# A relational layer in a four-layer graph kernel: records ordered by source block, and gathers in place of scatters with addition

## What was changed

The relational layer is prepared while other stages run. Relation rows are gathered by type for all 208 groups and stored to HBM (28 groups while source degrees are counted, 84 while the dense matrix is built, 72 in the first dense pass, 8 in each of the next three). In the first dense pass the place of each edge among those of its source block (100 nodes) is counted, by products with triangular matrices between the pieces of the dense pass. In the later four passes a record of 68 floats per edge (64 of the relation row, weight, source within the block, target) is scattered to its place, 52 groups to a pass, without addition; each source block starts at a tile of its own, so there are 1792 tiles instead of 1664, the rest filled with zeros. The relational layer then reads the records in order, gathers the target's row for each, and two products per tile with a weighted one-hot of the source sum 128 edges into 64 x 100 values, which VectorE adds into an accumulator in SBUF; the sums are turned back to nodes at the end. The eight tables and their clearing go; clearing the records takes 16 DMAs. A wait of VectorE for these loads before the chunks are prepared goes as well.

```diff
+REC = 68
+PLACED = 52
+RELATED = (28, 84, 72, 8, 8, 8)
...
 def count_src(nc, k):
...
+        @block.gpsimd
+        def _(pool):
+            for s in range(2):
+                pool.dma_start(k.related[s, :, :], k.types_i[:, 0:U * 64].bitcast(F32)).then_inc(k.related_out[s], 16)
+            gather_relations(nc, k, pool, 0, k.types_i, k.related_ring[0])
...
+            for j in range(6):
+                sp.dma_start(k.record_fill[j, :, :, :], k.zero_rows.unsqueeze(1).to_broadcast([P, 14, 8 * REC])).then_inc(k.late_loaded, 16)
+            sp.wait_ge(side_stored, 64)
...
 def prepare_chunks(nc, k):
...
-            dve.wait_ge(k.late_loaded, 16 * k.late_loads)
...
 def build_adjacency(nc, k):
...
+        @block.gpsimd
+        def _(pool):
+            gather_relations(nc, k, pool, 1, k.types_i, k.related_ring[0])
...
+def gather_relations(nc, k, pool, stage, types, ring):
+
+    first, count = sum(RELATED[0:stage]), RELATED[stage]
+    fetched, out, copied = k.related_in, k.related_out, k.related_step
+    at = 0 if types.shape[1] < k.groups * U else first
+
+    def fetch(i, s, n):
+        pool.wait_ge(out[s], 16 * (first // 2 + i + 1))
+        pool.sem_inc(k.paced, 1)
+        nc.gpsimd.tensor_copy(k.related_at[:, s, :], types[:, bass.ds((at + 2 * i + s) * U, U)]).then_inc(copied, 1)
+        pool.wait_ge(copied, first + 2 * i + s + 1)
+        pool.sem_inc(k.paced, 1)
+        for u in range(U):
+            nc.gpsimd.indirect_dma_start(ring[:, s, u, :], None, k.rel_embed, bass.IndirectOffsetOnAxis(k.related_at[:, s, u:u + 1], 0)).then_inc(fetched[s], 16)
+
+    def store(i, s):
+        pool.wait_ge(fetched[s], 16 * U * (first // 2 + i + 1))
+        pool.sem_inc(k.paced, 1)
+        pool.dma_start(k.related[bass.ds(first + 2 * i + s, 1), :, :].rearrange("a p c -> (a p) c"), ring[:, s, :, :].rearrange("p u f -> p (u f)")).then_inc(out[s], 16)
+
+    fetch(0, 0, 0)
+    fetch(0, 1, 0)
+    store(0, 0)
+    with pool.Fori(1, count // 2) as i:
+        fetch(i, 0, 0)
+        store(i - 1, 1)
+        fetch(i, 1, 0)
+        store(i, 0)
+    store(count // 2 - 1, 1)
+    for s in range(2):
+        pool.wait_ge(out[s], 16 * ((first + count) // 2 + 1))
...
-def sum_dense(nc, k):
+def sum_dense(nc, k, side):
...
+            if ranks:
+                ranks.load(act)
+                ranks.store(act)
+            if places:
+                places.load(act)
+                places.fill_all(act)
+
+        @block.gpsimd
+        def _(pool):
+            if ranks:
+                pool.wait_ge(ranks.loaded, 32)
+                gather_relations(nc, k, pool, 2, k.r_types, k.related_ring[1])
+            if places:
+                places.scatter_all(pool)
...
             def add(n, i, o):
+                if ranks:
+                    ranks.select(dve, n)
+                if places:
+                    places.select(dve, n)
...
             def pair(i, o):
...
                     ins.then_inc(used[slot], 1)
+                    if ranks:
+                        ranks.count(pe, i, piece)
...
+def rank_records(nc, k):
...
+    def select(dve, n):
+        for j in range(EACH):
+            g = n * EACH + j
+            mine = k.r_hot[:, j % 2, :, :, :]
+            dve.wait_ge(after, g + 1)
+            dve.sem_inc(k.paced, 1)
+            nc.vector.tensor_tensor(mine, alike(k.r_col, NB), each(k.r_hi[:, bass.ds(g * U, U)], NB), ALU.is_equal).then_inc(hot, 1)
+            dve.wait_ge(before, g + 1)
+            dve.wait_ge(hot, g + 1)
+            dve.wait_ge(step, g + 1)
+            nc.vector.tensor_tensor(k.r_product.rearrange("p (a c) -> p a c", a=2), flat(mine), tables, ALU.mult).then_inc(read, 1)
+            dve.wait_ge(read, g + 1)
+            nc.vector.tensor_reduce(k.r_rank[:, bass.ds(g * U, U)].rearrange("p (c o) -> p c o", o=2),
+                                    k.r_product.rearrange("p (c n o) -> p c o n", n=NB, o=2), AX.X, ALU.add).then_inc(step, 1)
...
+    def count(pe, n, piece):
+        if 0 < piece <= EACH:
+            g = n * EACH + piece - 1
+            mine = flat(k.r_hot[:, (piece - 1) % 2, :, :, :])
+            pe.wait_ge(read, g + 1)
+            pe.sem_inc(k.paced, 1)
+            for a in range(2):
+                ins = nc.tensor.matmul(k.ps[:, 2 + a, 0:4 * NB], k.r_not, mine[:, a, :], start=False, stop=False, skip_group_check=True)
+            ins.then_inc(after, 1)
+        if piece < EACH:
+            g = n * EACH + piece
+            mine = flat(k.r_hot[:, piece % 2, :, :, :])
+            pe.wait_ge(hot, g + 1)
+            pe.sem_inc(k.paced, 1)
+            for a in range(2):
+                ins = nc.tensor.matmul(k.ps[:, 2 + a, 0:4 * NB], k.r_tri, mine[:, a, :], start=False, stop=False, skip_group_check=True)
+            ins.then_inc(before, 1)
...
+def place_records(nc, k, side):
...
+    def fill_all(act):
+        def fill(i, s):
+            act.wait_ge(out[s], 16 * U * (ROUNDS * (side - 1) + i) + 16)
+            act.sem_inc(k.paced, 1)
+            act.dma_start(k.q_record[:, s, :, 0:64], k.related[bass.ds(first + SLOTS * i + s, 1), :, :].rearrange("a p (u f) -> (a p) u f", u=U)).then_inc(record_in[s], 16)
+            at = bass.ds((SLOTS * i + s) * U, U)
+            nc.scalar.copy(k.q_record[:, s, :, 64], k.wgt[:, bass.ds((first + SLOTS * i + s) * U, U)]).then_inc(record_in[s], 1)
+            nc.scalar.copy(k.q_record[:, s, :, 65], k.q_lo[:, at]).then_inc(record_in[s], 1)
+            nc.scalar.copy(k.q_record[:, s, :, 66], k.q_dst[:, at]).then_inc(record_in[s], 1)
+
+        act.wait_ge(made, 2)
+        with act.Fori(0, ROUNDS) as i:
+            for s in range(SLOTS):
+                fill(i, s)
...
+    def select(dve, n):
+        for s in range(SLOTS):
+            g = SLOTS * n + s
+            hi, rank = k.q_hi[:, bass.ds(g * U, U)], k.q_rank[:, bass.ds(g * U, U)]
+            dve.wait_ge(step, 6 * g + 1)
+            dve.wait_ge(out[s], 16 * U * (ROUNDS * (side - 1) + n) + 16)
+            dve.sem_inc(k.paced, 1)
+            nc.vector.tensor_tensor(k.q_hot, alike(k.q_col, NB), each(hi, NB), ALU.is_equal).then_inc(step, 1)
+            dve.wait_ge(step, 6 * g + 2)
+            nc.vector.tensor_tensor(k.q_product, k.q_hot.rearrange("p c n o -> p (c n o)"), k.q_off, ALU.mult).then_inc(step, 1)
+            nc.vector.scalar_tensor_tensor(k.q_extra, hi, 200.0, k.q_dummy, ALU.is_gt, ALU.mult).then_inc(step, 1)
+            dve.wait_ge(step, 6 * g + 4)
+            nc.vector.tensor_reduce(k.q_slot.rearrange("p (c o) -> p c o", o=2), k.q_product.rearrange("p (c n o) -> p c o n", n=NB, o=2),
+                                    AX.X, ALU.add).then_inc(step, 1)
+            nc.vector.tensor_tensor(k.q_extra, k.q_extra, rank, ALU.add).then_inc(step, 1)
+            dve.wait_ge(step, 6 * g + 6)
+            nc.vector.tensor_tensor(k.q_index[:, s, :], k.q_slot, k.q_extra, ALU.add).then_inc(step, 1)
+            dve.wait_ge(step, 6 * g + 7)
+            dve.sem_inc(slotted, 1)
+
+    def scatter_all(pool):
+        pool.wait_ge(loaded, 96)
+        if side == 1:
+            for s in range(SLOTS):
+                pool.dma_start(k.record[k.tiles_sorted * P + U * P + s:k.tiles_sorted * P + U * P + s + 1, 0:64], k.zeros[0:1, :]).then_inc(out[s], 16)
+        if side + 2 < len(RELATED):
+            gather_relations(nc, k, pool, side + 2, k.q_types, k.related_ring[2])
+
+        with pool.Fori(0, ROUNDS) as i:
+            for s in range(SLOTS):
+                pool.wait_ge(record_in[s], 19 * i + 19)
+                pool.wait_ge(slotted, SLOTS * i + s + 1)
+                pool.sem_inc(k.paced, 1)
+                for u in range(U):
+                    nc.gpsimd.indirect_dma_start(k.record[:, :], bass.IndirectOffsetOnAxis(k.q_index[:, s, u:u + 1], 0),
+                                                 k.q_record[:, s, u, :], None).then_inc(out[s], 16)
+        for s in range(SLOTS):
+            pool.wait_ge(out[s], 16 * U * ROUNDS * side + 16)
...
-def sum_by_dst(nc, k, from_table):
-
+def sum_by_dst(nc, k, from_table, side):
+
+    sum_dense(nc, k, side)
+    if side == 0:
+        offset_records(nc, k)
...
-def scatter_to_src(nc, k):
...
+def sum_by_src(nc, k):
...
+                    sp.dma_start(k.b_record[:, s, :, :], k.record_groups[bass.ds(SLOTS * r + s, 1), :, :, :].rearrange("a u p c -> (a p) u c")).then_inc(record_in[s], 16)
+        @block.scalar
+        def _(act):
+            with act.Fori(0, ROUNDS) as r:
+                for s in range(SLOTS):
+                    act.wait_ge(record_in[s], 16 * r + 16)
+                    nc.scalar.copy(k.b_index[:, s, :], k.b_record[:, s, :, 66]).then_inc(index[s], 1)
...
+            with pool.Fori(0, ROUNDS) as r:
...
+                    pool.wait_ge(index[s], r + 1)
+                    pool.sem_inc(k.paced, 1)
+                    for u in range(U):
+                        nc.gpsimd.indirect_dma_start(k.b_rows[:, s, u, :], None, k.table[0:k.n, :],
```

(197 more changed lines are left out.)

284 lines of the change are left out of this document (125 added, 159 removed).

## The program it belongs to

```python
n, e = 12500, 212500            # nodes, edges; 64 features; edges sorted by dst
h = relu(layernorm(x));  x = x + L0(h)      # normalised sum over edges
h = relu(layernorm(x));  x = x + L1(h)      # four graph convolutions
h = relu(layernorm(x))
msg = (h[dst] + rel_embed[edge_type]) * edge_weight[:, None]   # rel_embed: 500 x 64
x = x + segment_sum(msg, src, n)            # L2, the relational layer
h = relu(layernorm(x));  x = x + L3(h)      # message network over edges, then update
```

## Where the time went without the edit

| | |
|---|---|
| time, median of 3 runs | 12406.09 us (12400.22 to 12409.58) |
| profiled execution, its time and span | 12380.8 us, 12378.6 us |
| PE busy | 9863.1 us (80%) |
| DVE busy | 4215.6 us (34%) |
| ACT busy | 1661.5 us (13%) |
| POOL busy | 4476.3 us (36%) |
| indirect DMAs of the relational layer, POOL | 1664, 2737.5 us |
| indirect DMAs of the message layer, POOL | 1664, 1669.3 us |
| dense products, PE | 36000, 3930.1 us |

### Its profile

The page is one execution under the profiler, slowest core; times in us unless marked ns, Lnnn a source line. Parts: engine busy times, 40 slices in busy tenths (PEclk is TensorE's granted clock), DMA queues, the critical chain, the costliest instruction groups (busy, mean ns, idle before and its releaser), DMA issues. The chain is left out here.

```text
span 12378.6 us, 202663 instructions
## 1 busy us (share of the span) xinstructions
PE 9863.1 (80%) x79105; PEld 7587.5 (61%) x79105; DVE 4215.6 (34%) x5864; ACT 1661.5 (13%) x2557; POOL 4476.3 (36%) x3375
## 2 busy tenths in 40 slices
PE   5466399789989979979968888888888167777777
PEld 4344256455545646535658888888888156666666
DVE  7699700200010010020045555555555233333333
ACT  0277400100010010010011000000000011111112
POOL 0000000000000000000018888888888237777775
PEclk9855599899989989969965555555555568999988
DMA  8244466456556656646655555555555323333332
GB/s 150 89 199 193 140 197 199 138 173 196 179 159 197 197 158 199 195 129 196 198 128 120 121 121 121 121 120 118 119 120 121 92 88 119 120 119 119 120 118 88
DMA packets 1131366, 1792.56 MB, mean 145 GB/s; under 512 B 531408, under 2 KB 663882, under 8 KB 1125552
## 3 DMA queue, kind: packets, MB, share of 16 engines
q1 hardware_dynamic: 836617, 1618.86, 41.6%
q0 software_dynamic: 294320, 167.07, 9.8%
HBM read 1497.84 MB, written 317.49 MB: 147 GB/s over the span
## 5 line engine op out<-in xcount | busy, mean ns | idle before, releaser
L757 PE MATMUL ps<-tx 125*64 125x512 fp8e4 x36000 | 3930.1, 382 | 374.9 <-DMA tx<-pairs 295.1
L757 PEld LDWEIGHTS ps<-tx 125*64 125x64 bf16 x36000 | 2392.7, 111 | 1911.3 <-issue 427.7
L1549 POOL DMA_INDIRECT scattered<-work,tx x1664 | 2737.5, 1645 | 557.3 <-issue 491.9
L1605 PEld LDWEIGHTS ps<-rel_parts,acc 125*128 125x128 bf16 x19968 | 1667.4, 178 | 542.8 <-issue 306.2
L1605 PE MATMUL ps<-rel_parts,acc 125*128 125x64 bf16 x19968 | 1534.6, 248 | 508.4 <-DVE acc L1667 306.2
L1899 POOL DMA_INDIRECT tx<-u_table,idx_slot x1664 | 1669.3, 1003 | 682.7 <-issue 502.0
L638 POOL MEMSET acc<- 128x12800 f32 x3 | 32.3, 10764 | 5120.0 <-POOLq L1422 4872.2
L708 DVE SCALAR_TENSOR_TENSOR acc<-ps,acc 64x512 f32 x120 | 82.5, 687 | 3958.9 <-PE ps L757 3958.0
L1607 PE MATMUL ps<-tx 128*128 128x64 f32 x3328 | 1164.7, 452 | 0.0
L1953 PEld LDWEIGHTS ps<-tx 128*128 128x128 f32 x3328 | 862.1, 332 | 222.8 <-issue 188.8
L1607 PEld LDWEIGHTS ps<-tx 128*128 128x128 f32 x3328 | 948.9, 334 | 0.0
(11 more groups left out here) (238 smaller groups left out, 7763.4 us busy)
## 6 DMA issues: line engine op xcount, KB each, us to landing
tx<-pairs SPq DMA_DIRECT2D x1200, 640.0 KB, 4.0
tx<-dst_pad SPq DMA_DIRECT2D x208, 512.0 KB
tx<-src_pad SPq DMA_DIRECT2D x208, 512.0 KB
more<-type_pad SPq DMA_DIRECT2D x208, 512.0 KB
tx<-in_dst SPq DMA_DIRECT2D x207, 512.0 KB
pairs<-acc SPq DMA_DIRECT2D x13, 6400.0 KB, 16.8
pairs<-tx SPq DMA_DIRECT2D x12, 6400.0 KB, 16.8
tx<-pairs SPq DMA_DIRECT2D x100, 320.0 KB, 4.1
```

Source lines behind the costliest of these rows:

```text
L757: ins = nc.tensor.matmul(k.ps[64 * h:64 * h + 64, o, :], parts[:, part, at, :], k.pieces[slot][0:M, h, b, :], start=at + part == 0, stop=a ...
L1549: nc.gpsimd.indirect_dma_start(k.scattered[u][:, :], bass.IndirectOffsetOnAxis(k.s_idx[:, s, u:u + 1], 0), k.s_out[:, s, u, :], None, comp ...
L1605: nc.tensor.matmul(out, k.s_hot_type[:, o, c, :, u], k.rel_parts[:, c, 64 * q:64 * q + 64], start=c + q == 0, stop=False, skip_group_check ...
```

## Expected

The relational loop was taken as set by GpSimd, at 1792 gathers of 1.3 us, 2340 us. Savings of 1150 us and additions of 735 us turned 12406 us into near 12000 us, between 11600 and 12450; faster 0.78.

## Measured

The edit cost 4.1% of the run time.

The changed kernel takes 12917.17 us (median of four runs, 12909.81 to 12924.43) against 12403.15 us before: a ratio of 1.0414, with a 95% interval from 1.0396 to 1.0432. It is slower by 4%.

The account below looks back on a forecast made before the run.

Parts of the forecast that it names:

- The relational layer: Relational loop and table sum: gathers replace adding scatters, loop 3340 to 2340 us; 1000 us and 150 us less.
- turning the sums back: End of the relational layer: turning the accumulated sums back to nodes costs about 60 us, an estimate.
- The first dense pass: TensorE's first dense pass: 832 added products of 500 columns, a pair 0.22 us, cost 180 us more.
- The four later passes: Later dense passes: 416 scatters and piece reads each fill DMA engines and GpSimd; 80 us a pass, 320 us in all.
- the offsets: Behind the first dense pass: computing the offsets adds some 35 us.
- The price of a scattered row: Later dense passes: each scattered row costs a DMA engine 55 ns, 53248 rows and as many pieces near 360 us.
- The front: Source counts and adjacency stretch: 28 and 84 gather groups need 290 and 880 us of GpSimd; 200 us added for both.
- The way to slower that was named: Adjacency stretch: gathers beside saturated VectorE take 2.5 us, not 1.3; 800 us more, 12650 us; slower overall given 0.19.

## Review

### Why the prediction was wrong

The prediction was 12000 us, between 11600 and 12450, faster. The kernel became 514 us slower. Point by point:

- **The relational layer** was forecast to lose 1150 us, with a loop of 2340 us set by GpSimd's gathers. It lost 1112 us; the gathers run from 8075 to 10387 us, 2312 us, and turning the sums back, put at 60 us, took 65. This step held.
- **The first dense pass** was to grow by 180 us for the ranking products, at 0.22 us each. It grew from 823.5 to 1086.5 us, 263 us. The mechanism is right, the size low: a piece's period, 3.35 us before (803 us over the 240 pieces of full spans), became 4.31 us where it carries four ranking products, 0.24 us each. The last 16 ranking steps, for which the short last span leaves little dense work, stretch that span from 20 to 66 us.
- **The four later passes** were to lose 320 us, because DMA engines and GpSimd would be full. Neither was: inside the passes the DMA engines were busy for 79 to 81% and GpSimd for 47 to 58%. The passes took 820 to 828 us, as before (820); about 80 us were lost between them, and 23 us went to the offsets, put at 35. The price of a scattered row was the mistake. It was put at 55 ns, from a scatter with addition, and that figure is one of packets: a row cost 62 ns there. Without addition a row cost 13 ns and a piece read 18 ns, and a scatter took 0.99 us of GpSimd, not up to 1.9.
- **The front** was the step that failed. 200 us were put for the gathers beside the source counts and the adjacency matrix, because 84 groups were to need 880 us of GpSimd, close to the 910 us that the adjacency lasts. A group was priced at its eight gathers alone, 10.4 us; it took 13.4 us with the copy, the store and the wait, even with nothing beside it, so 84 groups need 1126 us. And the sum took it that GpSimd works beside a busy VectorE at its own pace; that it might be slower stood only in the way to slower. The source counts and chunk preparation cost 179 us, most of it for GpSimd's 28 groups, which go on until 545 us while the counting is done at 380 us. The adjacency stretch cost 1089 us. That is 1268 us in place of 200.
- **The way to slower that was named**, gathers at 2.5 us beside a saturated VectorE, 800 us more and 12650 us, had the place but not the kind: the gathers were not slowed, they were stopped.

**The main cause**: while VectorE runs products with two SBUF operands back to back, an instruction of GpSimd that reads SBUF can be held until the stream ends. The change put work there whose every group starts with such a read. One copy of 128x8 integers lasted 814 us, to the end of VectorE's stream, and 82 of the 84 groups were gathered afterwards, for 1103 us with all other compute engines idle. With those copies and gathers left out, the kernel took 11880.7 us where the kernel before took 12448.2 us on the same chip, 567 us less; so the loss comes from this place. Not all of it is the delay. The 84 groups need 1126 us and the stream lasts 843 us, so by these figures, an estimate, the delay is worth some 820 of the 1103 us, and some 280 us would be left without it.

It is not the copy as such: with the copies taken out and the gathers reading their offsets in place, a single gather lasted 786 us and the kernel took 12842 us, still 1.032 of before. It is not the change's other traffic: one copy added to the kernel before lasted 756 us, while eight memsets ahead of it took 1.24 us. And it is the unbroken stream, not a busy VectorE: with three memsets of 0.1 us added on VectorE behind each batch of three products, every copy was through within 0.74 us and the kernel took 12398 us in one run, level with the 12448 us of the kernel before on that chip.

The Trainium skill, on the page "SBUF — State Buffer", section "Who interferes with whom", says that a VectorE instruction with two SBUF inputs contends with a GpSimd instruction that reads SBUF and not with one that only writes. The copy of 756 us and the memsets of 0.16 us in the same stretch agree. The section also counts `tensor_tensor`, the instruction of VectorE's products, among those that did not stall DMA. The plain DMA of 0.59 us that GpSimd issued agrees; the gather of 786 us, whose offsets stand in SBUF, went the other way here, and the measurement decides.

What stays open: why some reads passed early in the stretch. One copy (0.43 us) and 16 gathers did in the changed kernel, 32 gathers in the one without copies, at 0.9 to 1.8 us each, before one was held for good, while VectorE's timeline shows products on end there too. Nor is it shown which step of a gather is held; that it is the read of its offsets is taken over from the copy. Which property of the products matters (their two SBUF operands, their f16 type, their broadcast operand) was not taken apart: the memsets that broke the stream read nothing from SBUF, and no run has VectorE working without a pause on one SBUF operand.

### What to carry to other kernels

Two engines' lengths do not make an overlap: before work is put on GpSimd beside VectorE, look whether VectorE has a stretch of two-operand SBUF work without pauses, and whether GpSimd's work there reads SBUF, offsets of an indirect DMA included. One GpSimd instruction with an absurd duration that ends with VectorE's last one is how the collision shows. Place such work beside stages in which VectorE waits (here the gathers beside the source counts and the first dense pass took 0.94 us in the median), or let VectorE do something without SBUF operands in between. Price a group by all that stands in its loop, not by its costliest instruction. And a price read from a scatter with addition does not hold for one without.

### What the runs showed of the hardware that was not expected

- A lock-out by another engine is not always shared out: one GpSimd instruction waited through some 1160 products of VectorE (814 us), without a turn between two of them; VectorE's own pace stayed at 841 us for its 400 batches, with and without the waiting copy.
- A wait of this kind is counted as busy time. GpSimd reads 835 us busy of 843 with 20 instructions in it.
- An indirect scatter of 272-byte rows without addition costs 990 ns of GpSimd and 13 ns of a DMA engine per row, against 1645 ns and 62 ns for 256-byte rows with addition; 49536 rows travelled in 12522 packets.
- DMA engines that are 79 to 81% busy instead of 65% did not slow the four later dense passes: their products waited 138 us for loads, 137 us before.
